# Sending rows to four experts in two halves, the first of them inside the attention before

## The diff under test

The dispatch (gate choice, ranking, scatter) is done for two halves of 16 items each, with blocks of their own: 19 and 19 in place of 35. The gate logits come from four extra columns of two products that exist already (the input product of the latent stage and the output product of the attention), so turning z again and the small gate products are gone. The first half is ranked on VectorE, normalised on ScalarE and scattered by GpSimd inside the last steps of the last attention, and SyncE loads the first 4 sets of weights and the first 12 blocks of rows there. The second half's choice and ranking are spread over the first blocks of the expert phase (VectorE after and within blocks 0 to 9, TensorE within blocks 4, 5, 8 and 9), and its 16 scatters follow GpSimd's first 5 stores. There are 15 row slots and 24 result slots, with at most 4 row loads and 4 stores under way; the down-weights move to another buffer and are loaded a phase or two earlier. A row is 260 words wide in place of 272.

```diff
...
-BLOCKS = B + N_EXP3 - 1
-ROW = 272
-LOW_ROWS = 30
-GROUPS = B // 4
-UP_SLOTS, ROW_SLOTS = 4, 4
+HALF = B // 2
+HALF_BLOCKS = HALF + N_EXP3 - 1
+BLOCKS = 2 * HALF_BLOCKS
+ROW = 2 * D + 4
+UP_SLOTS, ROW_SLOTS, Y_SLOTS, QUEUED = 4, 15, 24, 4
+CHOICES = 6
...
+        CHOICE_STEPS = (HALF + 7, HALF + 8, HALF + 9, HALF + 12, HALF + 13)
+        RANK_STEPS = (HALF + 11, HALF + 12, HALF + 15, HALF + 16)
+        NORM_STEPS = tuple(range(HALF + 9, HALF + 13))
+        SEND_STEP = HALF + 13
...
+            if L == "L4":
+                return ps[:, 7, 0:D + N_EXP3]
...
+                if L == "L4" and b + 7 in RANK_STEPS:
+                    next(chain)
...
                 stream = {"L1": x1_tiles, "L3": x_all, "L4": z_all}[L]
-                dst = stream[:, b, :]
+                dst = z_gate[:, b, :] if L == "L4" else stream[:, b, :]
                 nc.vector.tensor_tensor(dst, dst, product_at(L), ALU.add).then_inc(sem("x_updated"), 1)
-                if count == B:
+                if L == "L4":
+                    dve.wait_ge(*after("x_updated", b + 1))
+                    nc.vector.bn_stats(stats_all[:, b, :], z_all[:, b, :]).then_inc(sem("z_measured"), 1)
...
+                if L == "L4" and at_step(items) in CHOICE_STEPS:
+                    next(chain)
...
+            def join(b, k):
+                pool.wait_ge(*after("x_updated", b + 1))
+                nc.gpsimd.tensor_copy(row_of(b)[:, 2 * D:], ids[:, b, :]).then_inc(sem("so_joined"), 1)
+                nc.gpsimd.tensor_tensor(row_of(b)[:, D:2 * D], x_all[:, b, :], z_all[:, b, :], ALU.add
+                                        ).then_inc(sem("so_joined"), 1)
...
+            rows = iter(range(HALF))
+            def step(items):
+                for lag, stage in work:
+                    if lag in items:
+                        stage(*items[lag])
+                if at_step(items) >= SEND_STEP:
+                    for b in itertools.islice(rows, 2):
+                        send_row(pool, b)
+            whole_steps(pool, count, 9, step)
+            for b in rows:
+                send_row(pool, b)
...
+                if L == "L4" and at_step(items) in NORM_STEPS:
+                    norm_rows(act, NORM_STEPS.index(at_step(items)))
+                if L == "L4" and at_step(items) == CHOICE_STEPS[0]:
+                    take_root(act, 0)
...
+                    if L == "L4" and at_one + 1 in RANK_STEPS:
+                        rank_part(pe, 0, RANK_STEPS.index(at_one + 1), ps[:, 6, 448:512])
...
+            dve.wait_ge(sem("la_raw"), B)
+            V.tensor_tensor(z_gate[:, :, D:], lat_raw[:, :, LATENT:], inv_ln[:].unsqueeze(2).broadcast_to([128, B, N_EXP3]),
+                            ALU.mult).then_inc(sem("z_set"), 1)
...
                 pe.wait_ge(*after("rowT", b + 1))
                 if b == 0:
...
                 wait_reuse(pe, after("la_raw"), b, RING)
-                nc.tensor.matmul(ps[:, 2 + k, 0:320], rowT[:, k % 2, :], w_h1[:], start=True,
+                nc.tensor.matmul(ps[:, 2 + k, 0:320 + N_EXP3], rowT[:, k % 2, :], w_h1[:], start=True,
...
+        row_slots = kv_words[:, 0:ROW_SLOTS * ROW].rearrange("p (k n) -> p k n", k=ROW_SLOTS)
+        y_slots = q_words[:, ROW:ROW + Y_SLOTS * D].rearrange("p (k n) -> p k n", k=Y_SLOTS)
...
+        RANK_BLOCKS = (4, 5, 8, 9)
+        def rank_spot(g, part):
+            return ps[:, 3 + RANK_BLOCKS[part] % 2, 128:256] if g else ps[:, 6, 448:512]
+        def rank_part(pe, g, part, spot):
+            chosen = one_hot[:, g].rearrange("p e b -> p (e b)")
+            if part < 2:
+                pe.wait_ge(sem("so_choice"), CHOICES * g + 3)
+                nc.tensor.matmul(spot[:, 0:WIDE], (onesb, upperb)[part][:], chosen, start=True, stop=True)
+                return
+            pe.wait_ge(sem("so_choice"), CHOICES * g + 5)
+            for i in range(2):
+                c = 2 * (part - 2) + i
+                nc.tensor.matmul(spot[:, HALF_BLOCKS * i:HALF_BLOCKS * (i + 1)], b12_parts[:, 128 * c:128 * c + 128],
+                                 block_hot[:, blocks_of(g)], start=True, stop=True)
+        def choice(dve, g):
+            q = Seq(dve, sem("vector_step"), moments_taken)
+            V = nc.vector
+            items = slice(HALF * g, HALF * (g + 1))
+            st, inv = stats_all[:, items, :], inv_all[:, items]
+            part, var, apart, twice, square = (moment[:, i, 0:HALF] for i in range(5))
+            dve.wait_ge(sem("z_measured"), HALF * (g + 1))
+            q.count(V.tensor_tensor(apart, st[:, :, 1], st[:, :, 4], ALU.subtract))
...
+            q(V.tensor_tensor(var, part, apart, ALU.add))
+            dve.sem_inc(sem("so_choice"), 1)
+            yield
+            dve.wait_ge(sem("so_root"), g + 1)
+            q(V.reciprocal(inv, moment[:, 5, 0:HALF]))
...
+            q(V.scalar_tensor_tensor(inv, part, 1.5, inv, ALU.add, ALU.mult))
+            dve.sem_inc(sem("so_choice"), 1)
...
+            q(V.tensor_tensor(lg, z_gate[:, items, D:], inv.unsqueeze(2).broadcast_to(full), ALU.mult))
+            q(V.tensor_tensor(lg, lg, gate_b[:].unsqueeze(1).broadcast_to(full), ALU.add))
+            yield
...
+            q(V.tensor_tensor(one_hot[:, g].rearrange("p e b -> p b e"), eq, top.unsqueeze(2).broadcast_to(full), ALU.is_equal))
+            dve.sem_inc(sem("so_choice"), 1)
+            yield
...
+            q(V.tensor_tensor_scan(running, ones[:, 0:WIDE], sums, 0.0, ALU.mult, ALU.add))
...
+            q(V.tensor_tensor(running, running, sums, ALU.subtract))
+            yield
+            q(V.tensor_tensor(running, running, rank_spot(g, 1)[:, 0:WIDE], ALU.add))
+            yield
+            q(V.tensor_tensor(each, so_far[:, 1:5], so_far[:, 0:4], ALU.subtract))
...
+            q(V.tensor_reduce(slot_f[:], place3[:].rearrange("p e b -> p b e"), AX.X, ALU.add))
+            q(V.tensor_copy(slot_i[:, items], slot_f[:]))
+            dve.sem_inc(sem("so_choice"), 1)
+            yield
...
+            q(V.tensor_copy(block_i[:, 1, blocks_of(g)], far))
+            dve.sem_inc(sem("so_choice"), 1)
+            yield
+            for half in range(2):
+                q(V.tensor_copy(block_bias[:, 2 * half:2 * half + 2, blocks_of(g)],
+                                rank_spot(g, 2 + half)[:, 0:2 * HALF_BLOCKS].rearrange("p (c j) -> p c j", c=2)))
+                if half:
+                    dve.sem_inc(sem("so_choice"), 1)
+                yield
+        def take_root(act, g):
+            act.wait_ge(sem("so_choice"), CHOICES * g + 1)
+            nc.scalar.activation(moment[:, 5, 0:HALF], moment[:, 1, 0:HALF], ACT.Sqrt).then_inc(sem("so_root"), 1)
+        def norm_rows(act, part):
+            act.wait_ge(sem("so_choice"), 2)
+            for b in range(4 * part, 4 * part + 4):
+                nc.scalar.activation(row_of(b)[:, 0:D], z_all[:, b, :], ACT.Copy, scale=inv_all[:, b:b + 1]
+                                     ).then_inc(sem("so_rows"), 1)
+        def send_row(pool, b):
+            if b == 0:
+                pool.wait_ge(sem("experts_loaded"), 32)
+                pool.wait_ge(sem("so_choice"), 4)
+            if b == HALF:
+                pool.wait_ge(sem("so_scattered"), 16 * HALF)
+                pool.wait_ge(sem("so_choice"), CHOICES + 4)
+                pool.wait_ge(sem("so_rows"), HALF + 4)
+            if b < HALF:
+                pool.wait_ge(sem("so_rows"), b + 1)
+            pool.wait_ge(sem("so_joined"), 2 * (b + 1))
+            nc.gpsimd.indirect_dma_start(sorted_rows, bass.IndirectOffsetOnAxis(slot_i[:, b:b + 1], 0), row_of(b), None,
+                                         bounds_check=BLOCKS * 128 - 1, oob_is_err=False).then_inc(sem("so_scattered"), 16)
...
+        def stored(j):
+            return sem("bk_stored_%d" % (j % QUEUED)), 16 * (j // QUEUED + 1)
         def expert_vector(dve):
-            q = Seq(dve, sem("vector_step"), moments_taken)
             V = nc.vector
-            for b, n in RUNS:
-                V.tensor_tensor(runs_of(b, n)[:, :, 0:D], z_all[:, b:b + n, :],
-                                inv_all[:, b:b + n].unsqueeze(2).broadcast_to([128, n, D]),
+            chain = choice(dve, 1)
+            def norm_late(part):
+                b = HALF + 4 * part
+                V.tensor_tensor(rows_of_items(b, 4)[:, :, 0:D], z_all[:, b:b + 4, :],
+                                inv_all[:, b:b + 4].unsqueeze(2).broadcast_to([128, 4, D]),
                                 ALU.mult).then_inc(sem("so_rows"), 1)
...
             def add(j):
                 dve.wait_ge(sem("bk_down"), j + 1)
-                if j >= ROW_SLOTS:
-                    dve.wait_ge(sem("bk_stored_%d" % (j % ROW_SLOTS)), 16 * (j // ROW_SLOTS))
-                V.tensor_tensor(y_slots[:, j % ROW_SLOTS, :], ps[:, 3 + j % 2, 0:128], row_slots[:, j % ROW_SLOTS, D:2 * D],
+                if j in RANK_BLOCKS:
+                    next(chain)
+                if j >= Y_SLOTS:
```

(191 more changed lines are left out.)

136 lines of the change are left out of this document (41 added, 95 removed).

## The computation

```python
def moe(x, gate_w, gate_b, W1, b1, W2, b2):
    logits = x @ gate_w.T + gate_b
    top = jnp.argmax(logits, axis=-1)
    onehot = jax.nn.one_hot(top, N_EXPERTS, dtype=x.dtype)
    h = jax.nn.relu(jnp.einsum('btd,ehd->bteh', x, W1) + b1)      # 128 -> 512
    y = jnp.einsum('bteh,edh->bted', h, W2) + b2                  # 512 -> 128
    return jnp.einsum('bted,bte->btd', y, onehot)
x = x + mla_attention(rmsnorm(x, norm1_w), Wq, Wdkv, Wuk, Wuv, Wo, ln_g, ln_b)
x = x + moe(rmsnorm(x, norm2_w), gate_w, gate_b, W1, b1, W2, b2)
```

## The kernel as it stood

| | |
|---|---|
| median of 3 executions | 1405.88 us (1404.65 to 1409.05) |
| profiled execution, its own time | 1406.33 us |
| its span | 1404.5 us |
| mean granted TensorE clock | 0.876 |
| PE / DVE / ACT / POOL busy | 81% / 60% / 42% / 25% of the span |
| HBM traffic | 39.44 MB read, 11.62 MB written |

### One profiled run, no edit

The page is one execution under the profiler, slowest core; times in us unless marked ns, Lnnn a source line. Parts: engine busy times, 40 slices in busy tenths (PEclk is TensorE's granted clock), DMA queues, the critical chain, the costliest instruction groups (busy, mean ns, idle before and its releaser), DMA issues. The chain is left out here.

```text
span 1404.5 us, 36786 instructions
## 1 busy us (share of the span) xinstructions
PE 1136.3 (81%) x13775; PEld 838.4 (60%) x13775; DVE 841.9 (60%) x2613; ACT 587.2 (42%) x1391; POOL 347.6 (25%) x847
## 2 busy tenths in 40 slices
PE   3999988938849996999899999779999964066655
PEld 2888876724437772444455887527888844055545
DVE  4787749977456776999422787745777752011111
ACT  2788845642234662222243555672444420021211
POOL 0222211220402332000000221332455552611121
PEclk9999998969967997999798999876999975577887
DMA  9500000000000003000000000004000001332331
GB/s 289 149 4 3 3 2 1 2 1 1 2 0 2 3 3 120 1 1 1 1 1 1 3 3 3 1 2 169 3 3 3 3 2 66 107 90 85 99 95 50
DMA packets 35307, 48.37 MB, mean 34 GB/s; under 512 B 8297, under 2 KB 25450, under 8 KB 34800
## 3 DMA queue, kind: packets, MB, share of 16 engines
q1 hardware_dynamic: 31472, 39.29, 9.4%
q0 software_dynamic: 2656, 6.56, 1.2%
q10 hardware_dynamic: 1008, 0.16, 0.1%
HBM read 39.44 MB, written 11.62 MB: 36 GB/s over the span
## 5 line engine op out<-in xcount | busy, mean ns | idle before, releaser
L675 PE MATMUL ps<-qTm,kT 32*128 32x512 f32 (+1 forms) x1024 | 250.4, 553 | 1.8 <-ACT probs L578 1.6
L707 PE MATMUL ps<-kT,qTm 32*128 32x128 f32 x3200 | 250.8, 291 | 0.8 <-DVE kT L412 0.8
L707 PEld LDWEIGHTS ps<-kT,qTm 32*128 32x128 f32 x3200 | 226.7, 202 | 5.3 <-issue 2.2
L503 POOL CAST nm<-neg_max 128x16 bf16<-128x16 f32 (+1 forms) x132 | 27.0, 205 | 421.4 <-DVE neg_max L371 159.2
L578 ACT ACTIVATE probs<-ps 128x1024 f32<-128x1024 f32 x72 | 73.8, 1025 | 120.4 <-PE ps L717 120.4
L384 DVE TENSOR_REDUCE neg_max<-ps 128x8 f32<-128x1024 f32 x72 | 87.9, 1220 | 57.0 <-PE ps L707 57.0
L864 PE MATMUL ps<-probs,v_wide 128*32 128x128 f32 x3200 | 116.2, 279 | 4.6 <-DVE o_sb L433 1.7
L1872 DVE TENSOR_SCALAR probs<-ps,block_bias 128x128 f32<-128x128 f32 x70 | 21.3, 346 | 156.0 <-PE ps L1986 156.0
L675 PEld LDWEIGHTS ps<-qTm,kT 32*128 32x128 f32 x1024 | 85.5, 190 | 48.4 <-issue 38.9
L379 DVE TENSOR_REDUCE neg_max<-ps 128x4 f32<-128x512 f32 x128 | 82.1, 683 | 33.4 <-PE ps L707 33.3
L398 DVE TENSOR_TENSOR qTm<-ps,hmask 128x512 f32<-128x512 f32 (+1 forms) x132 | 73.2, 555 | 37.8 <-ACT nmT L556 20.6
(11 more groups left out here) (411 smaller groups left out, 2704.0 us busy)
## 6 DMA issues: line engine op xcount, KB each, us to landing
ctx_all<-in_W1T SPq DMA_DIRECT2D x35, 256.0 KB, 2.7
sorted_rows<-in_c_no_rows SPq DMA_DIRECT2D x1, 4760.0 KB, 19.4
q_all<-sorted_rows SPq DMA_DIRECT2D x35, 136.0 KB, 2.1
ctx_all<-in_ctx SPq DMA_DIRECT2D x4, 1024.0 KB, 10.4
ctx_all<-in_ctxT SPq DMA_DIRECT2D x2, 2048.0 KB, 10.5
x_all<-in_x SPq DMA_DIRECT2D x4, 512.0 KB, 6.9
tap_w<-in_conv_wT SPq DMA_DIRECT2D x1, 768.0 KB, 6.9
out<-q_all POOLq DMA_INDIRECT x35, 2.2
```

The source lines that it names most:

```text
L675: nc.tensor.matmul(ps[:, bank, at:at + N], kT[rows_of(g), k, :], qTm[rows_of(g), k, 0:N], start=True, stop=False, skip_group_check=True)
L707: last = nc.tensor.matmul(dst, qTm[rows_of(g), k, 128 * i:128 * i + 128], kT[rows_of(g), k, :], start=False, stop=True, skip_group_check=True)
```

## Timing with the edit

Faster: a run takes 8.9% less time than it did.

| | before | after |
|---|---|---|
| median | 1407.47 us | 1281.84 us (1276.2 to 1290.61) |
| ratio | | 0.9107, 95% interval 0.9046 to 0.9168 |
| span of the profiled execution | 1404.5 us | 1288.9 us |
| mean granted TensorE clock | 0.876 | 0.894 |
| PE / DVE / ACT / POOL busy | 81 / 60 / 42 / 25% | 86 / 66 / 46 / 28% |

What follows compares the result with a forecast made beforehand. Waits, not arithmetic, were taken to bound the kernel where the change acts. From 1405.9 us, removing 80 and 175 and adding 8, 118, 12 and 10 gave 1299 us; the prediction was 1300 us, between 1278 and 1330 us.

Steps and rivals of the forecast that it cites:

- The dispatch leaves the path, and about 8 us of 80 stay: Between last attention and first block: first half's choice and scatter run beside the TensorE-bound attention, leaving 8 of 80 us.
- A block costs 3.1 us once the circle is broken: Expert blocks: more slots break the 4-slot circle; 38 blocks at 3.1 us (118 us) replace 35 at 5.0 us (175 us).
- The second half's ranking costs the first blocks 12 us: First expert blocks: the second half's ranking on VectorE delays them by about 12 us.
- Some 10 us of stall where SyncE's queue stands behind the scatters: Before block 12's weights: SyncE's queue stands behind 16 scatters, 1.28 us apart, 20 us in all; about 10 us stall.
- the sum: Whole kernel: 1405.9 - 80 + 8 - 175 + 118 + 12 + 10 = 1299 us.
- The slower side: Expert blocks: stores, scatters and loads hold each other up, 7 us a block, 1425 us in all; chance of slower 0.03.

## Afterwards

### Why the prediction was right, and where it was not

**Direction and size.** The forecast was 1300 us (1278 to 1330) for a kernel of 1406 us, and the changed kernel takes 1281.8 us, 0.9107 of before (0.9046 to 0.9168). The main cause: two waits went, TensorE's wait for a row slot to come free, which had held a block at 5.0 us where it now takes 2.0 us, and its wait of 80 us for the dispatch. The two are almost independent. More slots alone, on the old kernel, took the time from 1405.7 to 1314.4 us, as the blocks' part (from the first turn of a block's rows to the end) fell from 178.5 to 81.2 us. Dispatch in halves alone, with 4 slots, took it to 1379.7 us: the 80 us fell to 2 us, but a block stayed at 5.0 us. The two gains, 91 and 26 us, sum to 117 of the 124 to 126 us that both give.

**"The dispatch leaves the path, and about 8 us of 80 stay."** Right in kind, too small in size: 17 us stayed. The first block starts 3.2 us after the attention's end for 79.9 us, but the attention grew from 200.1 to 214.2 us. In two other kernels with the same attention 12 us stayed (1.8 us, and an attention of 210.2 us). With the first 16 scatters moved behind the attention it still took 207.2 us, and 29.9 us passed between attention and blocks: the scatters cost the attention only 3 us. The other 7 to 8 us are two places, some 4 us each: TensorE waits 2.0 us for ScalarE, whose table of functions is changed for a square root and back (1.28 us each), and later 2.4 us for VectorE, which counts tokens by expert; after each wait some of its records are at the low clock.

**"A block costs 3.1 us once the circle is broken."** The circle is the store of a block, the load into the slot that it frees, the products and the addition of the next. The mechanism was right, the size was not: 2.0 us. The mistake was in reading the trace. I added 1.13 and 1.11 us for ups and downs (a block's 8 up and 8 down matmul records), and took 3.0 us of TensorE's busy time per block at a clock of 0.84 as the floor. But records overlap: in the dense stretch one block's are entered with 1.06, 1.11, 0.27 and 0.22 us, 2.7 us in all, and blocks follow each other every 2.01 us. And the clock of 0.84 belongs to a stretch in which TensorE waited 20 of 50 us; in the stretch without waits it was 1.00. In the old kernel with more slots the blocks came at the same 2.0 us (182 records in 20 us, 18 to a block). The rows of weight loads of the old kernel at the high clock give the better floor: 0.97 us for 8 of them, so twice 0.97, 0.14 for the turn and 0.10 for the bias are 2.2 us, and in the dense stretch weight loads fill 19.88 of 20 us. The Trainium skill, "Trainium Kernel Development and Optimization", section Performance Expectations, calls matmul busy time a bad metric, since matmuls are pipelined, and the busy share of the weight loads a good one. This trace agrees on the matmuls: 1.11 us are entered for 8 downs, and the next block's ups start 1.06 us after them with a turn between. The clock has to be allowed for with weight loads too: in the old stretch at 0.84 they were busy 27.7 us for 10 blocks, 2.8 us a block.

**"The second half's ranking costs the first blocks 12 us."** The first 12 blocks took 32.1 us, 8 us more than 12 at 2.0 us. Some 4 us of that lie before the third block's up products: the first two blocks ran at the low clock (2.07 us for 8 up records), and TensorE waited 2.2 us for ScalarE, whose square root for the second half stood in front of the next block's rows.

**"Some 10 us of stall where SyncE's queue stands behind the scatters."** The place and the mechanism were right, the size was 17.6 us. From the first of the 16 scatters to the moment when block 12's weights were there 25.8 us passed: 20.3 us of scatters, which the forecast counted, and 5.5 us for the last one's landing, a load of rows in front of the weights, and the weights themselves, which it did not. TensorE had 8.2 us of work meanwhile, some four blocks. These, too, were shorter than forecast: at 3.1 us a block they would be 12.8 us, an estimate from the ratio of 3.1 to 2.0, and the pause 13 us. So this term of the sum hung on another one. The scatters' start hangs on the blocks as well, since the ranking is spread over them: 23.9 us after the first turn of rows with blocks of 2.0 us, 35.7 us with 4 slots and blocks of 5 us. Loading 8 instead of 12 blocks of rows ahead, which puts four more blocks' weights in front of SyncE's wait, cut the pause to 9.4 us and the blocks' part from 111.8 to 104.8 us; the kernel took 1267.8 us, 14 us less, and only these 7 us are shown to come from it.

**Why the sum held.** In part by luck. Blocks with ranking and stall were forecast at 140 us and came, up to TensorE's last product, at 104.4 us; the attention and the phase's start cost 9 us more than allowed; and in the profiled execution the stages that the change does not aim at ended 13.8 us later. In the four other kernels of this study they ended 2 to 8 us later than in the old one, and 5.7 us later in the one of them with the old code there, so most of that is not shown to come from the change. Another 4 us are a mistake in the sum's picture of the old kernel: it took out 175 us (35 x 5.0) for old blocks that took 170.3 us up to TensorE's last product. So 1299 - 36 + 9 + 14 + 4 = 1290 us is the time of the profiled execution (1290.6 us), the slowest of the four behind the median of 1281.8. The total was right within 18 us while its blocks term was off by 36; without the 14 us of the earlier stages the sum would be 1276 us, below the range.

**The slower side.** Stores, scatters and loads all under way together were to hold each other up, at 7 us a block. Nothing of it: at 229 to 248 GB/s, over twice the old rate of 98, blocks stayed at 2.0 us.

### What to carry to other kernels

When a loop moves through slots with a store behind the products, read the circle from the chain of waits (store, load, products, add: 10.1 us here) and divide by the blocks it carries on (two, with 4 slots and a loop that holds a slot for two steps); here more slots alone gave 91 us for a few lines, and the rearrangement alone 26 us. For the floor after such a change use a dense stretch, or the weight loads, at the clock that a busy TensorE gets, not the busy time of records between waits. And in an in-order queue that issues loads for several purposes, look for what stands behind the longest wait: with 8 blocks of rows issued ahead in place of 12, the pause was 9.4 us for 17.6. And an engine that is off the path can be on it for a moment: a change of ScalarE's table and a piece of counting on VectorE cost the attention some 4 us each.

### What the runs showed of the hardware

- The two transfers of the circle take 2.25 us (64 KB scattered to the output by GpSimd) and 2.21 us (130 KB read by SyncE). The Trainium skill, "DMA: Bandwidth & Descriptors", section Anatomy of one DMA, gives some 2.0 us fixed and bytes / 436e3 us on top for transfers that GpSimd issues, so an estimate of 2.15 us for 64 KB; the trace agrees within 0.1 us. Of SyncE's loads in the old kernel, 136 KB took 2.1 us and 256 KB 2.7 us from issue to landing (medians of 35 each): 0.6 us for 120 KB more, so by estimate some 1.4 of the 2.1 us do not depend on the size. The 4.5 us of transfers in the circle of 10.1 us are mostly such fixed time, which slots hide.
- 16 indirect scatters of 128 rows are issued 1.29 us apart, 0.98 us of it busy, with the blocks running beside the first of them; in the old kernel, where nearly nothing ran beside them, the distance was 1.28 us.
- A change of ScalarE's table of functions takes 1.28 us, and a square root in the middle of exponentials pays it twice.
- TensorE, after standing for 17.6 us, starts again at the low clock: 2.04 us are entered for its first 8 up records, and 1.06 us in the dense stretch that follows, where the granted clock is 1.00.
